# A two-layer perceiver on one core: who splits keys and values into half-precision parts, and the order inside a cross attention step

## The chip, the cores and the metric

The kernel runs on one core of a Trainium2 chip. The metric is the device time of one execution in microseconds (us), the median of several runs. A profiled execution gives the trace from which the rows below are read.

The engines: TensorE (PE; its weight loads are PEld) multiplies matrices, VectorE (DVE) and ScalarE (ACT) work on elements, GpSimd (POOL) also works on elements, SyncE (SP) issues DMA transfers. Each engine takes its own instructions in order and waits on semaphores for the others.

## The reference

The input is x, two batches of 64 tokens by 1024, and a context ctx of two batches of 1024 tokens by 1024. Six stages each add to x a function of the normalised x:

- layer 0 cross block: a graph network over neighbours in a space-filling order of the context's coordinates;
- layer 0 attention: 16 heads of 64, rotary positions, causal;
- layer 0 feed-forward: a base product and gated low-rank experts;
- layer 1 cross attention: 32 query heads of 128, 4 key and value heads, over context and the 64 tokens themselves:

```python
k = (hidden_states @ Wk).reshape(b, kv_len, N_KV_HEADS, HEAD_DIM)
v = (hidden_states @ Wv).reshape(b, kv_len, N_KV_HEADS, HEAD_DIM)
scores = jnp.einsum('bqhgd,bkhd->bhgqk', q, k) * scale
attn = jax.nn.softmax(scores.astype(jnp.float32), axis=-1).astype(q.dtype)
out = jnp.einsum('bhgqk,bkhd->bqhgd', attn, v)
```

- layer 1 self attention: 32 heads of 128;
- layer 1 routing: a mixture of expert biases.

## The kernel before

All 128 tokens (two batches of 64) lie on the 128 partitions. Every stage is written out by hand for each engine, in the order in which that engine is to run it, with semaphores between the engines. There is no planner: a queue's order is the order of its program text.

**Keys and values.** The projections of the context to keys and values are made while the graph network's preparations run, and stay in SBUF as 32-bit numbers: `keysT` (128 dimensions by head, batch and token) and `vals` (16 tiles of 128 tokens by 512). Cross attention multiplies in 16-bit numbers in three products, high by high, high by low and low by high. So each 32-bit tile of 512 columns is split in place into a high part (rounded to 16 bits) and a low part (what is left). `split_kv` (L584) does this on GpSimd, one tile in three operations: a cast to the scratch tile `kv_tmp` (L590), a subtraction that writes the low part (L592), and a copy of the high part (L594), each waiting for the one before by a semaphore. Tiles 0 to 15 are keys, 16 to 31 are values (`kv_tile`). GpSimd's order is: the power operation of a layer normalisation (`powers`, L530), tiles 0 to 11 (L597), the four normalisations of the first attention (`normalise`, L577, L581), a power, tiles 12 to 17 (L601), a power, tiles 18 to 31 (L603), a power, and the normalisations of the second attention. TensorE waits for all 32 tiles at L1112, ahead of the cross attention's scores.

**The first attention.** After `layer_norm(0)` (VectorE, L1869) TensorE projects aq, ak and av from the weight ring in chunks of 512 columns (L910); ScalarE copies the results (L1391). VectorE waits for the late constants (`late_in`, L1934; seven transfers that SP issues at L456) and makes the rotary step of aq, then of ak (L1941 to L1945), each as soon as its projections are there. TensorE turns aq and ak (L973). The attention then goes in four groups: scores (L986), mask and maximum (VectorE, `group_max`, L1899 to L1904), exponential (ScalarE, L1404), reciprocal (VectorE, L1908), normalisation (GpSimd, L581), a turn (TensorE, `group_turn`, L995, waiting for `g_norm`), its copy (ScalarE, L1412), and the outputs (L1009). Two buffers alternate over the groups, so the maximum of group n + 2 waits for the turn of group n. The map by ao0 and ao1 (L1041) follows in between.

**The weight ring.** Weights come in chunks of 2 MB, one after the other, into three slots (`ring`); SP issues the load of a chunk when TensorE has used the chunk three before it (L390). From base0 on each chunk is split into 16-bit parts: ScalarE writes the high part in four parts (L1377, `split_high`), VectorE the low parts (L1860, `split_low`), which TensorE takes part by part. The high parts of base, xq, xk and xv lie in `arena`, those of later chunks in the place of the keys. In the loop over xq0 to xq7 (TensorE L1107, ScalarE L1462, VectorE L1994) ScalarE copies the projection out (L1389) and then splits the chunk after next, VectorE writes the projection's low part (`project_low`, L1989 and L1991) and then that chunk's low part.

**The cross attention.** It runs over 32 tiles n, in a loop of 34 steps on each of TensorE (L1181), ScalarE (L1513) and VectorE (L2048). In step n TensorE does `x_out_turn(n - 2)` (turns the finished rows of tile n - 2, L1179, waiting for ScalarE's `t_row_ev`), `x_scores(n + 2)` (six products, L1124), `x_turn(n)` (nine transpositions of the probabilities in three groups, L1154) and `x_outputs(n - 1)` (27 products, L1168). ScalarE does `x_out(n - 2)` (the high part of the turned rows, L1502), `x_exp(n + 1)` (L1475, L1477), `x_turn_out(n)` (the high parts of the turned probabilities, L1487, L1490) and `x_rows_out(n - 1)` (scales and copies the rows, L1495). VectorE does `x_low(n - 2)` (the low part of the turned rows, L2046), `x_recip(n)` (L2017, L2020), `x_max(n + 2)` (the maximum over the scores, L2004, L2005) and `x_probs_low(n)` (L2039). The ninth transposition of `x_turn(n)`, which writes the PSUM bank that the turned rows of tile n - 2 also use, waits for that tile's low part:

```python
if j == 2 and n >= 2:
    pe.wait_ge(S["t_olo"], n - 1)
```

Two score banks alternate; `x_scores(n + 2)` waits for the exponential of tile n.

Of the kernel before, what the change touches and what calls it, by code (L numbers as in the profile page):

```python
# [13 lines left out]
F16 = mybir.dt.float16  # L14
I32 = mybir.dt.int32
U32 = mybir.dt.uint32
ALU = mybir.AluOpType
# [4 lines left out]
B, C, N = 2, 64, 1024  # L22
# [17 lines left out]
KV = N + C  # L40
CHUNK = 4096
SLOTS = 3
CTX_OPEN = 28
ARENA = 19616
# [16 lines left out]
XTILES = 32  # L61
# [9 lines left out]
def build(nc, a, out):  # L71
    ctx = ExitStack()
    with ctx:
# [13 lines left out]
        keysT = sb("keysT", [P, 4, B * KV], F32)  # L87
# [67 lines left out]
        def heads(ap, n):  # L155
# [64 lines left out]
        keys16 = keysT[:].bitcast(F16).rearrange("p h (b n) -> p h b n", b=B)  # L220
        vals16 = vals[:].bitcast(F16)
        kv_tmp = arena[:, ARENA - CHUNK - 256:ARENA - CHUNK].bitcast(F16)
        hTs = wlin[:].rearrange("p w l n -> p (w l n)").bitcast(F16).rearrange("p (z k n) -> p z k n", z=2, k=KT)
        blin = sb("blin", [P, 2], F32)
        wconv = [sb(f"wconv{l}", [P, OUTC[l]], F32) for l in range(2)]
# [37 lines left out]
                 "g_s g_masked g_max g_negmax g_exp g_recip g_norm g_t g_tev g_pv g_oev tail_ps tail_ev tail_max "  # L263
                 "t_s t_max t_exp t_t t_tev t_pv t_oev y0_ps y_ps x_half gate_max gate_exp gate_ready gateT_ps gateT_ev "
                 "route_max route_exp route_ready routeT_ps routeT_ev dchain "
                 "wide_hi wide_lo hT_hi hT_lo t_olo g_olo kv_hi kv_lo kv_split proj_lo t_plo t_recip t_row_ev t_ot").split()
        S = {n: sem(n) for n in names}
        scattered = [sem(f"scattered{r}") for r in range(RUNS)]
        g01_in = [sem(f"g01_in{b}") for b in range(B)]
# [251 lines left out]
        def _(pool):  # L521
# [62 lines left out]
            def split_kv(lo, hi):  # L584

                for i in range(lo, hi):
                    raw, low, high = kv_tile(i)
                    if i:
                        pool.wait_ge(S["kv_split"], i)
                    nc.gpsimd.tensor_copy(kv_tmp, raw).then_inc(S["kv_hi"], 1)  # L590
                    pool.wait_ge(S["kv_hi"], i + 1)
                    nc.gpsimd.tensor_tensor(low, raw, kv_tmp, ALU.subtract).then_inc(S["kv_lo"], 1)  # L592
                    pool.wait_ge(S["kv_lo"], i + 1)
                    nc.gpsimd.tensor_copy(high, kv_tmp).then_inc(S["kv_split"], 1)  # L594

            powers(3 + RUNS)
            split_kv(0, 12)  # L597
            for n in range(AGROUPS):
                normalise(n)
            powers(4 + RUNS)  # L600
            split_kv(12, 18)  # L601
            powers(5 + RUNS)
            split_kv(18, 32)  # L603
            powers(6 + RUNS)
            for n in range(AGROUPS, AGROUPS + SGROUPS):
                normalise(n)
# [63 lines left out]
        def _(pe):  # L670
# [438 lines left out]
            project_turned("xk")  # L1109
            project_split("xv")  # L1110
            pe.wait_ge(S["proj_lo"], len(LOWED))
            pe.wait_ge(S["kv_split"], 32)  # L1112

            def x_scores(n):
                b, h, g = n // 16, n // 4 % 4, n % 4
# [65 lines left out]
            for n in range(XTILES + 2):  # L1181
                if n == 0:
                    pe.wait_ge(S["tail_ev"], 4)
                if n >= 2:
                    x_out_turn(n - 2)
                if n + 2 < XTILES:
                    x_scores(n + 2)
                if n < XTILES:
                    x_turn(n)
                if 1 <= n <= XTILES:  # L1190
                    x_outputs(n - 1)
# [23 lines left out]
        def _(act):  # L1215
# [229 lines left out]
            for nm, dst in (("aq", aqT), ("ak", akT)):  # L1445
                turn_out(nm + "0", dst[:, 0:4, :])
                turn_out(nm + "1", dst[:, 4:8, :])
            groups(0, AGROUPS, 0.125, "av1", av[:, 512:N])
            split_high("base0")
            tokens_out(1)  # L1450
            split_high("base1")
# [59 lines left out]
                tail_out(c)  # L1511
            act.wait_ge(S["tail_ev"], 4)
            for n in range(XTILES + 2):  # L1513
                if n >= 2:
                    x_out(n - 2)
                if n + 1 < XTILES:
                    x_exp(n + 1)
                if n < XTILES:
                    x_turn_out(n)
                if 1 <= n <= XTILES:  # L1520
                    x_rows_out(n - 1)
                if 4 <= n < 4 + PARTS:
                    split_high("xo0", n - 4, n - 3)
# [26 lines left out]
        def _(dve):  # L1550
            chain = [0]

            def link(ins):

                chain[0] += 1
                ins.then_inc(S["vchain"], 1)
                dve.wait_ge(S["vchain"], chain[0])

            V = nc.vector
# [371 lines left out]

            layer_norm(0)

            dve.wait_ge(S["late_in"], LATE)  # L1934
            for i, v in enumerate((aq, ak)):
                dve.wait_ge(S["proj_ev"], 2 * i + 2)
                v4 = v.rearrange("p (h n t) -> p h n t", h=16, t=2)
                r4 = rot.rearrange("p (h n t) -> p h n t", h=16, t=2)
                s4 = sinn.rearrange("p (n t) -> p n t", t=2)
                for e in range(2):  # L1940
                    last = V.tensor_tensor(r4[:, :, :, e], v4[:, :, :, 1 - e], s4[:, :, e].unsqueeze(1).broadcast_to([P, 16, 32]), ALU.mult)  # L1941
                link(last)
                v3, r3 = heads(v, 64), heads(rot, 64)
                link(V.tensor_tensor(v3, v3, cosn.unsqueeze(1).broadcast_to([P, 16, 64]), ALU.mult))
                V.tensor_tensor(v3, v3, r3, ALU.add).then_inc(S["rope_ready"], 1)  # L1945
                dve.wait_ge(S["rope_ready"], i + 1)
# [99 lines left out]
                V.tensor_tensor(z[1], heads(x_bank[n % 2][:, 2 * P:3 * P], 64), z[0], ALU.subtract).then_inc(S["t_olo"], 1)  # L2046

            for n in range(XTILES + 2):  # L2048
                if n >= 2:
                    x_low(n - 2)  # L2050
                if n < XTILES:
                    x_recip(n)
                if n + 2 < XTILES:
                    x_max(n + 2)
                if n < XTILES:
                    x_probs_low(n)
                if 8 <= n < 8 + PARTS:
                    split_low("xo0", n - 8, n - 7)
# [119 lines left out]
```

## Time and profile before

| what | value |
|---|---|
| median of 3 runs | 1356.79 us (1353.72 to 1360.06) |
| profiled execution, own time | 1354.61 us |
| its span, first to last instruction | 1352.8 us |
| busy share of the span: PE, DVE, ACT, POOL | 82%, 71%, 50%, 37% |
| mean granted TensorE clock | 0.935 of full speed |
| chain that ended last, by engine | PE 46%, DVE 23%, issue 11%, ACT 7%, POOL 7%, DMA 5% |

The chain is followed back from the last instruction: at each step to what released it, or to the instruction before it on its engine. Times in the trace count from the start of the span. The transformer part, which the change touches, begins at about 770 us. A timeline row gives start, length, engine, line of the kernel, operation and what it writes and reads; consecutive instructions of one kind are merged (x4), and in brackets stands the engine's idle time ahead of it and what ended that. The granted clock (PEclk) is 1.00 at 2.4 GHz and 0.50 at 1.2 GHz.

### The profile page before, as it was taken

The numbers are of one execution on the slowest core, as the hardware profiler recorded it, in microseconds if no ns is written. First come the engines' busy times: TensorE is split into PE (matmuls) and PEld (weight loads), VectorE is DVE, ScalarE is ACT, GpSimd is POOL, SyncE is SP. The second block draws the span as 40 slices with busy tenths as digits, with TensorE's granted clock in tenths as the row PEclk, the third lists the DMA queues.
The fourth block names the chain that finished last, engine by engine and source line by source line (L and its number), as shares of the span: only waits on it lengthen the run. The fifth ranks groups of instructions, "written<-read, shape, count | busy, mean of one in ns | idle before, by whom it ended". The sixth has DMA issues, their size and how long they took to land.

```text
span 1352.8 us, 58480 instructions
## 1 busy us (share of the span) xinstructions
PE 1104.6 (82%) x26129; PEld 775.7 (57%) x26129; DVE 956.0 (71%) x2040; ACT 676.5 (50%) x1285; POOL 494.8 (37%) x478
## 2 busy tenths in 40 slices
PE   3999968787677767988999498777899989789786
PEld 1444434665566656776788244367567764587333
DVE  4589782786777666885998522889677767776664
ACT  0352122455344535675777104455577766566661
POOL 0274713684368424862443181689000000000100
PEclk9999989899788978998999799979999999899897
DMA  9020210001010101010001463647400007798450
GB/s 369 26 101 7 87 63 24 25 14 35 10 45 17 35 4 48 17 56 18 0 0 50 168 247 148 241 168 281 183 2 1 2 1 293 252 343 321 166 201 16
DMA packets 22774, 138.15 MB, mean 102 GB/s; under 512 B 4784, under 2 KB 9776, under 8 KB 15488
## 3 DMA queue, kind: packets, MB, share of 16 engines
q1 hardware_dynamic: 17328, 127.58, 25.9%
q0 software_dynamic: 5328, 8.95, 1.9%
q8 instruction: 79, 1.29, 0.4%
q14 instruction: 39, 0.32, 0.1%
HBM read 130.72 MB, written 5.80 MB: 101 GB/s over the span
## 4 chain that ended last, share of the span: by engine, by line
PE 46%; DVE 23%; issue 11%; ACT 7%; POOL 7%; DMA 5%; DVEq 0%; POOLq 0%; ACTq 0%
DVE ring L1860 7%; PE ps_s L768 7%; DMA ring<-in_wstream 4%; PE ps_pt L778 3%; PE ps_pt L790 3%; POOL sorted_d L482 3%; PE ps_s L1124 3%; POOL arena L517 2%; PE ps_pt L1154 2%; PE ps_o L1168 2%; PE ps_vh L1168 2%; DVE arena L1679 2%; PE ps_s L748 2%; PE ps_vh L635 2%; PE ps_o L910 2%
## 5 line engine op out<-in xcount | busy, mean ns | idle before, releaser
L1310 ACT ACTIVATE arena<-ps_s 128x512 f32<-128x512 f32 x264 | 153.1, 594 | 56.9 <-PE ps_s L768 55.7
L768 PE MATMUL ps_s<-wph,arena 64*30 64x64 f16 (+1 forms) x11264 | 169.4, 213 | 10.0 <-issue 9.4
L768 PEld LDWEIGHTS ps_s<-wph,arena 64*30 64x30 f16 x11264 | 143.4, 97 | 42.1 <-issue 39.4
L1860 DVE SCALAR_TENSOR_TENSOR ring<-ring,keysT 128x1024 f16<-128x1024 f32 x108 | 124.9, 1219 | 53.4 <-ACT keysT L1377 53.4
L482 POOL DMA_INDIRECT sorted_d<-arena,rowidx x128 | 128.3, 1002 | 33.6 <-issue 33.0
L517 POOL TENSOR_TENSOR arena<-ring 128x480 f16<-128x480 f32 (+1 forms) x88 | 91.2, 1058 | 101.7 <-DVE arena L1792 98.4
L517 POOL TENSOR_TENSOR arena<-arena 128x480 f16<-128x480 f32 (+1 forms) x88 | 91.7, 1062 | 90.2 <-DVE arena L1792 80.6
L530 POOL TENSOR_TENSOR small<-small 128x1 f32<-128x1 f32 (+1 forms) x11 | 6.1, 559 | 319.2 <-DVE small L1567 301.9
L1377 ACT ACTIVATE keysT<-ring 128x1024 f16<-128x1024 f32 x108 | 105.1, 1047 | 27.9 <-DMA ring<-in_wstream 27.9
L1330 ACT COPY arena<-ps_pt 128x256 f32<-128x256 f32 (+1 forms) x88 | 42.2, 479 | 118.4 <-PE ps_pt L790 118.3
L748 PE MATMUL ps_s<-arena 64*30 64x30 f16 x5632 | 68.0, 179 | 35.0 <-issue 26.4
L790 PE MATMUL ps_pt<-arena 128*30 128x64 f32 (+1 forms) x2816 | 88.2, 266 | 7.5 <-issue 6.4
L1860 DVE SCALAR_TENSOR_TENSOR ring<-ring,arena 128x1024 f16<-128x1024 f32 x52 | 81.3, 1617 | 13.2 <-ACT arena L1377 13.1
L1786 DVE TENSOR_REDUCE rsum<-arena 128x16 f32<-128x480 f32 x88 | 57.0, 648 | 46.8 <-ACT arena L1317 46.7
L778 PE MATMUL ps_pt<-ident,arena 128*128 128x128 f32 x352 | 63.1, 307 | 30.9 <-DVE arena L1792 24.8
L748 PEld LDWEIGHTS ps_s<-arena 64*30 64x30 f16 x5632 | 60.3, 90 | 41.6 <-issue 38.4
L790 PEld LDWEIGHTS ps_pt<-arena 128*30 128x30 f32 x2816 | 66.3, 117 | 11.9 <-issue 8.8
L1771 DVE TENSOR_REDUCE rmax<-ps_s 128x16 f32<-128x480 f32 x88 | 57.3, 651 | 22.2 <-PE ps_s L748 22.0
L1323 ACT COPY arena<-ps_pt 128x512 f32<-128x512 f32 x88 | 51.6, 586 | 42.4 <-PE ps_pt L778 41.0
L1776 DVE TENSOR_TENSOR arena<-ps_s,rmax 128x240 f32<-128x240 f32 x176 | 63.6, 403 | 9.7 <-DVE rmax L1771 0.5
L581 POOL TENSOR_TENSOR arena<-arena,gsum 128x512 f32<-128x512 f32 x12 | 12.5, 1039 | 158.4 <-DVE gsum L1908 158.4
L1679 DVE TENSOR_SCALAR_CACHE_REDUCE arena<-arena,key 128x1024 f16<-128x1024 f32 (+3 forms) x64 | 51.6, 806 | 26.2 <-DMA arena<-keys_d 26.2
(417 smaller groups left out, 2690.5 us busy)
## 6 DMA issues: line engine op xcount, KB each, us to landing
ring<-in_wstream SPq DMA_DIRECT2D x50, 2048.0 KB, 8.1
ring<-in_wstream SPq DMA_DIRECT2D x4, 1024.0 KB, 7.6
arena<-keys_d POOLq DMA_DIRECT2D x2, 2048.0 KB, 9.0
arena<-feat_d SPq DMA_DIRECT2D x10, 256.0 KB, 3.7
ring<-feat_d SPq DMA_DIRECT2D x10, 256.0 KB, 5.3
vals<-in_wstream SPq DMA_DIRECT2D x1, 2048.0 KB, 19.2
arena<-in_wstream SPq DMA_DIRECT2D x1, 2048.0 KB, 24.6
sorted_d<-arena,rowidx POOLq DMA_INDIRECT x128, 2.2
```

The costliest lines, as they stand in the source:

```text
L482: pool.indirect_dma_start(out=sorted_d[r], out_offset=bass.IndirectOffsetOnAxis(ap=rowidx[:, col:col + 1], axis=0), in_=fn[:, k, 64 * b:64 ...
L517: nc.gpsimd.tensor_tensor(dst[:, :, skip:HALF, :], win(r, lo + skip, HALF - skip), centre(r, lo + skip, HALF - skip), ALU.subtract).then_i ...
L748: mm = nc.tensor.matmul(ps_s[32 * j:32 * j + TROWS, 0, hb, c0:c0 + TROWS], xs, xs, start=False, stop=(g, k) == (3, 1), skip_group_check=True)
L768: mm = nc.tensor.matmul(bank[32 * qd:32 * qd + TROWS, jj * O:(jj + 1) * O], xt[q, par, k, TROWS * a:TROWS * (a + 1)], wph[layer][q, k, hl, :],
L778: mm = nc.tensor.transpose(pt_bank[:, P * g:P * (g + 1)], p_turn[:, par, g], ident[:])
L790: mm = nc.tensor.matmul(h_bank[32 * j:32 * j + TROWS, O * g:O * (g + 1)], pt_sb[:, c0:c0 + TROWS], y_sb[:, par, O * a:O * (a + 1)], start= ...
L1310: nc.scalar.activation(y_sb[:, u % 2, 512 * i:512 * i + 512], y_bank[i % 2], ACT.Copy, scale=1.0 / WSCALE)\
L1377: nc.scalar.activation(high[:, q], raw[:, q], ACT.Copy, scale=WSCALE).then_inc(S["wide_hi"], 1)
L1679: counted(V.tensor_scalar(spare(N - P * k), keyrow[:, m, P * k:N], mine, 0.0, ALU.is_lt, ALU.add, accum_out=cnt[:, 1, col:col + 1]))
L1771: V.tensor_reduce(top, s_ps, AX.X, ALU.max).then_inc(S["row_max"], 1)
L1776: sub = V.tensor_tensor(p_split[:, par, f, :, :, 0:TROWS], s_ps[:, f].rearrange("p (g h) n -> p g h n", h=2), top[:, f].rearrange("p (g h) ...
L1860: V.scalar_tensor_tensor(low[:, q], raw[:, q], WSCALE, high[:, q], ALU.mult, ALU.subtract)\
```

## The change

GpSimd splits tiles 0 to 15, the keys, all ahead of the first attention's normalisations, and no values. VectorE splits the values in four wide splits of four tiles each: two ahead of the rotary step of aq, after the wait for the late constants, and two ahead of that of ak. Each wide split is a cast of 2048 elements into a new scratch tile `kv_wide`, a subtraction and a copy; the operations wait for each other by semaphores, and each wide split for the one before. `kv_wide` lies where the high part of base0 will be, so ScalarE waits for the four wide splits ahead of `split_high("base0")`. TensorE waits for 16 tiles and four wide splits in the place of 32 tiles.

In a cross attention step TensorE does `x_scores(n + 2)` ahead of `x_out_turn(n - 2)`; ScalarE does `x_exp(n + 1)` ahead of `x_out(n - 2)`; VectorE does `x_recip(n)` and `x_max(n + 2)` ahead of `x_low(n - 2)`.

```diff
+        kv_wide = arena[:, ARENA - CHUNK:ARENA - CHUNK + 4 * 256].bitcast(F16).rearrange("p (c n) -> p c n", n=512)
...
             powers(3 + RUNS)
-            split_kv(0, 12)
+            split_kv(0, 16)
             for n in range(AGROUPS):
                 normalise(n)
             powers(4 + RUNS)
-            split_kv(12, 18)
             powers(5 + RUNS)
-            split_kv(18, 32)
             powers(6 + RUNS)
...
-            pe.wait_ge(S["kv_split"], 32)
+            pe.wait_ge(S["kv_split"], 16)
+            pe.wait_ge(S["kv_wide"], 4)
...
             for n in range(XTILES + 2):
                 if n == 0:
                     pe.wait_ge(S["tail_ev"], 4)
+                if n + 2 < XTILES:
+                    x_scores(n + 2)
                 if n >= 2:
                     x_out_turn(n - 2)
-                if n + 2 < XTILES:
-                    x_scores(n + 2)
                 if n < XTILES:
                     x_turn(n)
...
+            act.wait_ge(S["kv_wide"], 4)
             split_high("base0")
...
             for n in range(XTILES + 2):
+                if n + 1 < XTILES:
+                    x_exp(n + 1)
                 if n >= 2:
                     x_out(n - 2)
-                if n + 1 < XTILES:
-                    x_exp(n + 1)
                 if n < XTILES:
                     x_turn_out(n)
...
+            def split_wide(i):
+
+                if i < 4:
+                    raw, z = vals[:, 4 * i:4 * i + 4, :], vals16[:, 4 * i:4 * i + 4, :].rearrange("p c (z n) -> p c z n", z=2)
...
+                if i:
+                    dve.wait_ge(S["kv_wide"], i)
+                high = kv_wide[:, 0:raw.shape[1], :]
+                link(V.tensor_copy(high, raw))
+                link(V.tensor_tensor(z[:, :, 0, :], raw, high, ALU.subtract))
+                V.tensor_copy(z[:, :, 1, :], high).then_inc(S["kv_wide"], 1)
+
             dve.wait_ge(S["late_in"], LATE)
             for i, v in enumerate((aq, ak)):
+                for c in range(2 * i, 2 * i + 2):
+                    split_wide(c)
                 dve.wait_ge(S["proj_ev"], 2 * i + 2)
...
             for n in range(XTILES + 2):
-                if n >= 2:
-                    x_low(n - 2)
                 if n < XTILES:
                     x_recip(n)
                 if n + 2 < XTILES:
                     x_max(n + 2)
+                if n >= 2:
+                    x_low(n - 2)
                 if n < XTILES:
                     x_probs_low(n)
```

## Rows read from the trace of the kernel before

**Rows 1.** the page's chain of waits, line by line, whole span

```profile
DVE ring L1860 7%; PE ps_s L768 7%; DMA ring<-in_wstream 4%; PE ps_pt L778 3%; PE ps_pt L790 3%; POOL sorted_d L482 3%; PE ps_s L1124 3%; POOL arena L517 2%; PE ps_pt L1154 2%; PE ps_o L1168 2%; PE ps_vh L1168 2%; DVE arena L1679 2%; PE ps_s L748 2%; PE ps_vh L635 2%; PE ps_o L910 2%
```

**Rows 2.** timeline of SP's DMA queue: start, length (us), instruction

```profile
775.52 0.43 SPq L456 DMA_DIRECT2D arena<-in_bthr  x1
```

**Rows 3.** DMA issues by tile from 740 us: KB, us to landing

```profile
arena<-in_bthr SPq DMA_DIRECT2D x1, 0.5 KB, 5.1
```

**Rows 4.** VectorE's timeline: start, length (us), instruction, [idle before <- releaser]

```profile
793.98 2.26 DVE L1941 TENSOR_TENSOR arena<-arena 128x512 f32<-128x512 f32 x2 [16.57 <-ACT arena L1391]
```

**Rows 5.** GpSimd's timeline, 765 to 823

```profile
777.94 0.61 POOL L590 CAST arena<-keysT 128x512 f16<-128x512 f32 x1
...
793.46 0.61 POOL L590 CAST arena<-keysT 128x512 f16<-128x512 f32 x1
...
801.08 0.61 POOL L590 CAST arena<-keysT 128x512 f16<-128x512 f32 x1
...
821.76 1.04 POOL L581 TENSOR_TENSOR arena<-arena,gsum 128x512 f32<-128x512 f32 x1 [12.65 <-DVE gsum L1908]
```

**Rows 6.** groups by line and form, VectorE: count, busy us, mean ns, idle before

```profile
L1703 DVE CAST arena<-ring 128x2048 f16<-128x2048 f32 x2 | 2.4, 1219 | 0.0
```

**Rows 7.** VectorE's timeline, 856 to 950 and 1168

```profile
856.17 2.10 DVE L1889 TENSOR_SCALAR arena<-x,small 128x512 f32<-128x512 f32 x2 [0.67 <-POOL small L530]
...
861.59 6.42 DVE L1860 SCALAR_TENSOR_TENSOR ring<-ring,arena 128x1024 f16<-128x1024 f32 x4
...
872.04 7.37 DVE L1860 SCALAR_TENSOR_TENSOR ring<-ring,arena 128x1024 f16<-128x1024 f32 x4
...
948.52 4.61 DVE L1860 SCALAR_TENSOR_TENSOR ring<-ring,arena 128x1024 f16<-128x1024 f32 x4
...
1168.91 1.00 DVE L1889 TENSOR_SCALAR arena<-x,small 128x512 f32<-128x512 f32 x2 [0.66 <-POOL small L530]
```

**Rows 8.** GpSimd's timeline, 916 to 922

```profile
916.37 1.49 POOL L590 CAST arena<-vals 128x512 f16<-128x512 f32 x1
...
921.57 1.49 POOL L590 CAST arena<-vals 128x512 f16<-128x512 f32 x1
```

**Rows 9.** TensorE's timeline, 827 and 884

```profile
827.43 0.66 PE L995 MATMUL ps_pt<-ident,arena 128*128 128x128 f32 x4
...
884.15 1.12 PE L887 MATMUL ps_pt<-ident,arena 128*128 128x128 f32 x4 [8.81 <-DVE arena L1889]
```

**Rows 10.** one stretch: us; busy PE, PEld, DVE, ACT, POOL; PEclk; DMA

```profile
890.00:892.00 2.00, 2.00 (x22) 2.00 (x20) 2.00 (x2) 0.98 (x2) 1.92 (x1) 0.50 0.00 0
```

**Rows 11.** the chain of waits in order of time: start, length (us), what

```profile
904.55 6.97 DVE ring L1860 x4
...
926.89 6.75 DVE ring L1860 x4
...
1188.60 4.64 DVE ring L1860 x4
...
1208.65 4.64 DVE ring L1860 x4
```

**Rows 12.** timeline of all engines in one cross step, 1030 to 1037

```profile
1031.42 0.14 PEld L1179 LDWEIGHTS ps_o<-ident,arena 128*128 128x128 f32 x1 [0.63 <-ACT arena L1495]
...
1031.59 1.46 PE L1124 MATMUL ps_s<-keysT,arena 128*128 128x512 f16 x6
...
1032.08 0.29 DVE L2046 TENSOR_TENSOR arena<-ps_o,arena 128x128 f16<-128x128 f32 x1 [0.81 <-ACT arena L1502]
...
1033.08 1.22 DVE L2004 TENSOR_REDUCE xsum<-ps_s 128x1 f32<-128x1024 f32 x1 [0.44 <-PE ps_s L1124]
...
1033.75 0.27 PE L1154 MATMUL ps_o<-ident,arena 128*64 128x128 f32 x1
...
1034.47 1.28 DVE L2039 TENSOR_TENSOR arena<-ps_pt,arena 128x512 f16<-128x512 f32 x2
...
1036.09 0.14 PEld L1179 LDWEIGHTS ps_vh<-ident,arena 128*128 128x128 f32 x1 [0.63 <-ACT arena L1495]
```

More of the change, by code:

```diff
@@ L265, in build @@
                  "route_max route_exp route_ready routeT_ps routeT_ev dchain "
-                 "wide_hi wide_lo hT_hi hT_lo t_olo g_olo kv_hi kv_lo kv_split proj_lo t_plo t_recip t_row_ev t_ot").split()
+                 "wide_hi wide_lo hT_hi hT_lo t_olo g_olo kv_hi kv_lo kv_split kv_wide proj_lo t_plo t_recip t_row_ev t_ot").split()
         S = {n: sem(n) for n in names}
@@ L1932, in _ @@
             layer_norm(0)
+            def split_wide(i):
+                if i < 4:
+                    raw, z = vals[:, 4 * i:4 * i + 4, :], vals16[:, 4 * i:4 * i + 4, :].rearrange("p c (z n) -> p c z n", z=2)
+                else:
+                    h, b = divmod(i - 4, B)
+                    raw = keysT[:, h, b * KV:b * KV + N].rearrange("p (c n) -> p c n", n=512)
+                    z = keys16[:, h, b, 0:2 * N].rearrange("p (c z n) -> p c z n", z=2, n=512)
+                if i:
[4 more added lines that the diff above has]
+                V.tensor_copy(z[:, :, 1, :], high).then_inc(S["kv_wide"], 1)
             dve.wait_ge(S["late_in"], LATE)
             for i, v in enumerate((aq, ak)):
+                for c in range(2 * i, 2 * i + 2):
+                    split_wide(c)
                 dve.wait_ge(S["proj_ev"], 2 * i + 2)
```

## The prediction

> **What bounds the kernel now.** I began with the page's chain of waits: no one engine holds the end, and the conversion of weights on VectorE (L1860) is its largest entry with TensorE's small products [rows 1]. So the change is read stage by stage, in three places.
>
> First, VectorE's and GpSimd's timelines from the start of the transformer part, around 775 us. VectorE stands idle 16.6 us before the first rotary step, whose input the projections give at 793.98 [rows 4]. GpSimd splits keys and values there: tiles 2 to 7 take 793.46 - 777.94 = 15.52 us, 2.59 each, but tiles 8 to 10, beside VectorE's rotary step, are 7.62 us for two [rows 5]. After twelve tiles GpSimd waits for its first normalise at 821.76; TensorE turns that tile at 827.43 [rows 5, 9].
>
> Second, the stretch 856 to 958, where weights are converted for base, xq, xk and xv. L1860 takes 6.75 to 6.97 us for four parts while GpSimd splits values [rows 11]; once GpSimd has ended the same line with the same tiles takes 4.61, and in the later sq stretch 4.64 [rows 7, 11]. GpSimd shows the reverse: one tile from 916.37 to 921.57, 5.20 us against 2.59 [rows 5, 8]. The two engines take turns. The weight chain pays for it: three chunks take 926.89 - 904.55 = 22.3 us there, and 1208.65 - 1188.60 = 20.05 in the sq stretch, where the stream and TensorE set the pace [rows 11].
>
> Third, one cross attention step on all engines. Steps repeat every 4.67 us: the turn back starts at 1036.09, the step before it at 1031.42, and its weight load has waited 0.63 us for ScalarE's row copy [rows 12]. That wait is TensorE's only one in a step.
>
> **The change, part by part.** Durations are from the profiled execution: span 1352.8, own time 1354.61, so 1.8 us lie around the span; it is 2.2 below the median of the three runs, 1356.79.
>
> *Part A, the first attention.* VectorE gets four wide splits, two ahead of each rotary step, each a cast, a subtraction and a copy of 2048 elements. The cast is 1.22 (L1703). The subtraction has two inputs, as L1860, which takes 4.64 / 4 = 1.16 for 1024 elements: 2.32 [rows 6, 11]. No row shows a copy from 16 to 16 bits; its bounds are nothing and the cast's 1.22, the nearest row, which I take. Alone a wide split is 4.8 us. Beside GpSimd an operation gains (6.75 - 4.64) / 4 = 0.53 us [rows 11], so 6.4. They wait for the late constants: the last is issued at 775.52 and lands 5.1 later, 780.6 [rows 2, 3]. Two end at 793.4, just ahead of 793.98: covered. The second two push the second rotary step back some 5 us, and the turn of ak by about 2; both vanish behind what follows.
>
> The Trainium skill, "VectorE: DVE Perf Modes", section "The perf-mode tier table", gives 0.69 us for a copy of 2048 16-bit elements. By it VectorE would have 4 x 0.53 = 2.1 us less to do, and the sum below would be about 2 us lower; no row here shows it.
>
> GpSimd now splits sixteen tiles ahead of its first normalise. Sixteen alone end at 775.35 + 16 x 2.59 = 816.8 (the start is 777.94 less one tile). The two rotary steps cost 7.62 - 5.18 = 2.4 each: 4.9 more. In the 6.4 us of a wide split GpSimd gets one tile through, three operations against three, as at L1860; alone it would do 2.47. So each costs 1.47 x 2.59 = 3.8, four 15.2. It ends at 836.9; the normalise, 1.04 [rows 5], at 837.9. The first turn, 827.43 before, starts at 838.0: **+10.5 us**. Behind that wait stand TensorE's third and later groups, ao0 and ao1, and through `g_t` VectorE's third maximum; the second normalise is queued behind the first on GpSimd. None has other work to run, so the delay reaches base0. Nothing that moves issues a transfer, and SP's order stays; GpSimd's later power operations find its queue empty. Bounds: nothing, if GpSimd does its four extra tiles inside the 12.6 us that it idled; 20, if it gets no tile through during the splits. Turns are what the trace shows [rows 8, 11].
>
> TensorE then idles over 9 us there. It idles 8.81 before 884.15 today, and 0.50 is the granted clock in 890 to 892, still [rows 9, 10]. Part B shortens that later gap to about 4 us. I set the two against each other at nothing, plus or minus 4.
>
> *Part B, base to xv.* GpSimd has nothing to do there. The normalisation pair L1889 falls from 2.10 to 1.00, base1's conversion from 6.42 to 4.64, xq0's from 7.37 to 4.64, and the next pair again by 1.1 [rows 7, 11]. These stand behind each other through the gate's small operations up to the normalised tokens of 884.15: -1.1 - 1.8 - 2.7 - 1.1 = -6.7. TensorE's base maps, which move by 1.1 only, end at 875.34 (884.15 less 8.81) - 1.1 = 874.2, about where xq0's conversion then ends, so little is given back. From xq1 to xv nine chunks go from 22.3 / 3 = 7.45 to 20.05 / 3 = 6.68 each: -6.9. VectorE alone could go to 4.64 plus its low parts; the slots of the weight ring hold it, as in sq. Sum **-13.4**, bounds -7 (the stream gives nothing) and -18. The removed wait of TensorE for 32 tiles was never late: GpSimd's last tile falls before 946, the xk and xv products after it.
>
> *Part C, the cross steps.* TensorE issues scores before the turn back, so the row copy hides behind them: -0.63 a step. But VectorE now does x_max(n+2) before x_low(n-2), and TensorE's ninth transposition in x_turn(n) waits for that low part (t_olo, L1148); x_outputs(n-1) is queued behind it. From the start of the scores: x_max starts 1033.08 - 1031.59 = 1.49 later; the next VectorE operation starts 1034.47 - 1033.08 = 1.39 after that; x_low takes 0.29: 3.17, and 0.05 to reach TensorE. The ninth transposition, 1033.75 - 1031.59 = 2.16 after the scores today, would be ready 0.17 later, at 2.33, with the turn back between; it waits to 3.22. From it to the end of issue of the outputs is 1036.09 - 0.63 - 1033.75 = 1.71 [rows 12]. A step is 4.93 us, +0.26. It holds where both the low part and a later maximum exist, n = 2 to 29: 28 x 0.26 = **+7.3**. The exponential that now stands ahead of ScalarE's low copy, and xo0's four conversions, may add 2 more; left to the range. Bounds: -17.6 (28 x 0.63, no new wait) and +12.
>
> Sum: 10.5 - 13.4 + 7.3 = +4.4: 1359.0 against the profiled time, 1361.2 against the median. I take **1360**. Part A may be overpriced by the copy, part C underpriced.
>
> **The rivals.**
> *Cold TensorE (slower).* The granted clock stays at 1.2 GHz after the new gap for as long as after 884.15, some 8 us by [rows 9, 10]; at half rate they lose 4 us, and the shorter gap in part B still falls. 1364. For: the gap is as long, and work after it is sparse. Against: ao0 is dense. It decides once the clock is below 1 for over 5 us after the first turn. The Trainium skill, "TensorE: Matmul & The Clock Gate", part 1, has idle time halve the clock; the 0.50 agrees.
> *GpSimd is in time (faster).* If wide splits hold it back by under 1 us each, the first turn keeps its place: part A is 0, the time 1349 to 1351. For: 12.6 us of idle. Against: 5.20 against 2.59 [rows 5, 8].
> *The step loses its wait (faster).* If x_low reaches TensorE before the ninth transposition, part C is -17.6: 1335. Against: VectorE's order, which can't deliver before the maximum.
> *The change does not do what it says.* L1860's 6.75 could belong to the addresses in arena and not to GpSimd; then B is 0 and the time 1373. Against: 4.61 on the same tiles after GpSimd's end [rows 7].
>
> **How the numbers follow.** Forecast 0.52, its own range 1354 to 1367 by the clock, the copy and part C's extra; cold TensorE 0.20; GpSimd in time 0.13; no new wait 0.10; no port 0.05. The range 1346 to 1370 leaves out the no-wait case, most of the no-port case and some tails. A measurement of this kernel can tell about 0.5%, 6.8 us. Faster: 0.10 and half of 0.13, 0.17. Slower: most of the cold case 0.16, no-port 0.05, a third of the forecast, 0.17: 0.38. Same: 0.45. The forecast is no measurable change, leaning to slower.
>
> **What would show it.** After: GpSimd's sixteenth tile ends near 837 and the first group turn waits for it; L1860 in xq at 4.6 for four parts and three chunks near 20 us; cross steps at 4.93 with TensorE waiting for x_low before the ninth transposition, and no wait before the turn back. It is wrong if the first turn starts before 832, if xq keeps 7.4 a chunk, or if steps are under 4.67.

## The result, and the profile after

| what | before | after |
|---|---|---|
| median of 8 runs each | 1357.89 us (1350.74 to 1361.78) | 1367.14 us (1363.03 to 1373.63) |
| profiled execution, own time | 1354.61 us | 1363.03 us |
| its span | 1352.8 us | 1361.2 us |
| mean granted TensorE clock | 0.935 | 0.932 |

The ratio is 1.0089, with a 95% interval of 1.0062 to 1.0116: slower by about 12 us (the two medians stand 9.25 us apart), more than the 0.5% that can be told from no change. The forecast was 1360 in a range of 1346 to 1370, so the time lies inside the range, and of the three chances the one for slower (0.38) came true, not the likeliest (same, 0.45).

The line numbers have shifted, by eighteen at most: the low part of the weights is now L1861, the pair of the normalisation L1890, the first group turn L994, the low part of the turned rows L2064, the maximum in a cross step L2022. The page's chain of waits, whole span, by engine and by line:

```profile
PE 42%; DVE 22%; POOL 11%; issue 11%; ACT 7%; DMA 6%; DVEq 0%; POOLq 0%; ACTq 0%
PE ps_s L767 7%; DMA ring<-in_wstream 5%; DVE ring L1861 4%; PE ps_pt L777 3%; PE ps_pt L789 3%; POOL sorted_d L483 3%; PE ps_s L1124 3%; DVE xsum L2022 2%; POOL arena L518 2%; PE ps_o L1168 2%; PE ps_vh L1168 2%; PE ps_s L747 2%; POOL keysT L593 2%; DVE arena L1680 2%; PE ps_vh L634 2%
```

Against [rows 1] three changes matter here. VectorE's L1861 fell from 7% to 4% of the span: the gain that the change was expected to bring is there. GpSimd's share of the chain grew from 7% to 11%, with the key split (L593) as a new entry. And `xsum`, the maximum of the cross steps (L2022), stands in the list with 2%; it did not before. GpSimd is busy for less of the span (37% before, 32% now), VectorE for about as much (71% and 70%), and the kernel is slower.

Where the time went, by stages. All start at GpSimd's power operation of the normalisation ahead of the first attention (774.72 us before, 771.60 after; the code ahead of it is the same, and the 3.1 us between the two executions are not counted).

| from, to | before | after | difference | predicted |
|---|---|---|---|---|
| power operation to first group turn | 52.71 | 60.40 | +7.7 | +10.5 |
| to base's power operation | 28.15 | 30.14 | +2.0 | 0 (clock, ±4) |
| to xq's power operation | 27.13 | 22.60 | -4.5 | -6.7 |
| to the low part of xv | 75.99 | 68.54 | -7.4 | -6.9 |
| to the last turn back of the cross steps | 157.12 | 171.67 | +14.6 | +7.3 |
| to the end of the span | 236.98 | 236.25 | -0.7 | 0 |
| sum | 578.08 | 589.60 | +11.5 | +4.4 |

The predicted rows add to +4.2, not +4.4: the two terms of part B make -13.6, where the prediction writes -13.4. Parts A and B all but cancel (-2.3 with the clock, against a predicted -2.9), and the loss is the cross steps, at twice the price that was put on them.

**Part A.** GpSimd's timeline, 780 to 833; then VectorE's, 777 to 785; then TensorE's, 813 to 887:

```profile
780.18 2.56 POOL L595 COPY keysT<-arena 128x512 f16<-128x512 f16 x1
...
830.33 0.61 POOL L595 COPY keysT<-arena 128x512 f16<-128x512 f16 x1
830.90 2.04 POOL L582 TENSOR_TENSOR arena<-arena,gsum 128x512 f32<-128x512 f32 x2
```

```profile
777.64 1.47 DVE L1946 CAST arena<-vals 128x2048 f16<-128x2048 f32 x1 [3.35 <-DMA arena<-in_bthr]
779.15 3.12 DVE L1947 TENSOR_TENSOR vals<-vals,arena 128x2048 f16<-128x2048 f32 x1
782.31 0.98 DVE L1948 COPY vals<-arena 128x2048 f16<-128x2048 f16 x1
783.32 1.52 DVE L1946 CAST arena<-vals 128x2048 f16<-128x2048 f32 x1
```

```profile
813.78 1.09 PE L972 MATMUL ps_pt<-ident,arena 128*128 128x128 f32 x8 [2.16 <-DVE arena L1963]
...
832.00 1.12 PE L994 MATMUL ps_pt<-ident,arena 128*128 128x128 f32 x4 [2.94 <-POOL arena L582]
...
885.93 1.54 PE L886 MATMUL ps_pt<-ident,arena 128*128 128x128 f32 x8 [3.75 <-DVE arena L1890]
```

A wide split takes 783.32 - 777.64 = 5.7 us; GpSimd's copy, 0.61 alone, takes 2.56 when it waits behind VectorE's subtraction. GpSimd no longer idles 12.65 us ahead of its first normalise [rows 5]: its sixteenth tile ends at 830.94 and the normalise follows at once. TensorE turns at 832.00, having waited 2.94 us, where the turn of before had no wait [rows 9]. So 2.9 of the +7.7 us are the wait for the sixteenth tile. Of the rest, 1.8 stand in the turn of ak, which waits for the later rotary step (42.2 us after the power operation, 40.4 before), and 3.0 between the two turns: 832.00 - 2.94 - 813.78 = 15.3 us of TensorE's own time, which was 12.3 before (experiments 4 and 8 show why).

The granted clock around these waits (us; busy PE, PEld, DVE, ACT, POOL; PEclk; DMA share; GB/s):

```profile
817.00:820.00 3.00, 3.00 (x14) 2.23 (x12) 2.15 (x4) 0.02 (x1) 2.73 (x5) 0.50 0.21 87
...
832.00:836.00 4.00, 4.00 (x17) 3.45 (x18) 1.55 (x3) 1.71 (x7) 0.94 (x1) 0.50 0.46 197
836.00:840.00 4.00, 3.33 (x15) 2.59 (x14) 1.73 (x4) 1.87 (x7) 1.04 (x1) 0.50 0.00 0
840.00:844.00 4.00, 3.01 (x18) 2.11 (x17) 0.18 (x1) 2.77 (x11) 1.04 (x1) 0.74 0.01 4
...
866.00:870.00 4.00, 4.00 (x19) 3.37 (x18) 3.40 (x4) 4.00 (x6) 0.00 (x0) 0.57 0.24 100
...
888.00:892.00 4.00, 3.82 (x37) 3.85 (x38) 3.62 (x4) 3.88 (x5) 0.00 (x0) 0.50 0.00 0
```

The clock is at 0.50, 1.2 GHz, behind the turn of ak, and again for some 10 us after the late first turn. Before, it was 1.00 from 812 us to base's power operation, and the stretch from the first turn to that operation 2.0 us shorter. The gap ahead of xq shrank from 8.81 to 3.75 us, and the clock behind it is 0.50 all the same, as in [rows 10].

**Part B.** VectorE's timeline, 862 to 882, the first of TensorE's base maps, then the chain of waits in order of time through xq (start, length, what):

```profile
862.73 1.00 DVE L1890 TENSOR_SCALAR arena<-x,small 128x512 f32<-128x512 f32 x2 [0.68 <-POOL small L531]
...
867.89 4.63 DVE L1861 SCALAR_TENSOR_TENSOR ring<-ring,arena 128x1024 f16<-128x1024 f32 x4
...
876.08 4.62 DVE L1861 SCALAR_TENSOR_TENSOR ring<-ring,arena 128x1024 f16<-128x1024 f32 x4
881.36 0.69 DVE L1879 SCALAR_TENSOR_TENSOR x<-ps_vh,x 128x512 f32<-128x512 f32 x1 [0.65 <-PE ps_vh L1102]
```

```profile
869.00 0.80 PE L1092 MATMUL ps_vh<-arena,wlin 128*128 128x512 f16 x2
```

```profile
896.16 8.22 DMA ring<-in_wstream
905.49 4.64 DVE ring L1861 x4
916.70 7.79 DMA ring<-in_wstream
925.60 4.64 DVE ring L1861 x4
```

All three terms have their predicted sizes (1.00, 4.63, 4.62 against 2.10, 6.42, 7.37 in [rows 7]). But VectorE, early now, waits 0.65 us for TensorE's base maps (L1092 to L1102). In xq three chunks take 925.60 - 905.49 = 20.1 us, as in sq [rows 11], and the weight transfers have come onto the chain between the conversions.

**Part C.** One cross step in the chain of waits (two pieces of issue under 0.04 us and the second operation of the maximum, 0.21, left out), then from the timelines of all engines:

```profile
1031.66 1.42 PE ps_s L1124 x6
...
1033.10 1.23 DVE xsum L2022
...
1034.57 0.21 DVE arena L2064
1034.78 0.14 issue
1034.92 0.27 PE ps_o L1154
1035.19 1.61 PE ps_vh L1168 x27
1036.80 1.42 PE ps_s L1124 x6
```

```profile
1031.59 1.47 PE L1124 MATMUL ps_s<-keysT,arena 128*128 128x512 f16 x6
...
1033.39 0.26 ACT L1503 CAST arena<-ps_o 128x128 f16<-128x128 f32 x1
...
1034.49 0.28 DVE L2064 TENSOR_TENSOR arena<-ps_o,arena 128x128 f16<-128x128 f32 x1
...
1034.92 0.27 PE L1154 MATMUL ps_o<-ident,arena 128*64 128x128 f32 x1 [0.87 <-DVE arena L2064]
```

The chain is a closed loop: scores, maximum, low part, ninth transposition, outputs, scores. The high part is written by 1033.65 (L1503), but its low part starts only at 1034.49, since VectorE is in the maximum. From the scores of one step to those of the next it is 1036.80 - 1031.66 = 5.14 us against 4.67 [rows 12]: 28 x 0.47 = 13.2 of the 14.6. The four steps beside xo0's conversions take 5.28, and the last one with a turn back, n = 30, 4.36 instead of 3.76; those two make up most of the rest.

### The profile page after: what moved, and what is told of

The parts are those of the page before. It is cut to its first block, busy times and chain, and to the rows that moved or that the text cites. A ratio compares the mean times of both kernels' runs of the same rounds, so it can differ in the third digit from the quotient of the medians.

```text
span 1361.2 us, 58444 instructions
## 1 busy us (share of the span) xinstructions
PE 1113.0 (82%) x26129; PEld 777.2 (57%) x26129; DVE 958.0 (70%) x2052; ACT 674.9 (50%) x1285; POOL 438.0 (32%) x430
## 4 chain that ended last, share of the span: by engine, by line
PE 42%; DVE 22%; POOL 11%; issue 11%; ACT 7%; DMA 6%; DVEq 0%; POOLq 0%; ACTq 0%
PE ps_s L767 7%; DMA ring<-in_wstream 5%; DVE ring L1861 4%; PE ps_pt L777 3%; PE ps_pt L789 3%; POOL sorted_d L483 3%; PE ps_s L1124 3%; DVE xsum L2022 2%; POOL arena L518 2%; PE ps_o L1168 2%; PE ps_vh L1168 2%; PE ps_s L747 2%; POOL keysT L593 2%; DVE arena L1680 2%; PE ps_vh L634 2%
## 5 line engine op out<-in xcount | busy, mean ns | idle before, releaser
L1861 DVE SCALAR_TENSOR_TENSOR ring<-ring,keysT 128x1024 f16<-128x1024 f32 x108 | 124.9, 1220 | 53.6 <-ACT keysT L1377 53.6
L1330 ACT COPY arena<-ps_pt 128x256 f32<-128x256 f32 (+1 forms) x88 | 42.2, 480 | 120.0 <-PE ps_pt L789 120.0
L1861 DVE SCALAR_TENSOR_TENSOR ring<-ring,arena 128x1024 f16<-128x1024 f32 x52 | 60.4, 1219 | 22.9 <-ACT arena L1377 22.8
L1323 ACT COPY arena<-ps_pt 128x512 f32<-128x512 f32 x88 | 51.6, 587 | 40.4 <-PE ps_pt L777 38.9
L777 PEld LDWEIGHTS ps_pt<-ident,arena 128*128 128x128 f32 x352 | 41.0, 153 | 43.5 <-issue 24.7
```

Source lines behind the costliest of these rows:

```text
L777: mm = nc.tensor.transpose(pt_bank[:, P * g:P * (g + 1)], p_turn[:, par, g], ident[:])
L1861: V.scalar_tensor_tensor(low[:, q], raw[:, q], WSCALE, high[:, q], ALU.mult, ALU.subtract)\
```

## The experiments

All are compared with the kernel before, in five rounds, but for the last, which is one execution. The three stages in the table are counted as above: A from the power operation to the first group turn, B from there to the low part of xv, C the cross steps. What follows C, code that no kernel changes, took 236.0 to 240.7 us; that spread is not explained here.

| kernel | A | B | C | ratio |
|---|---|---|---|---|
| before | 52.7 | 131.3 | 157.1 | 1 |
| after | 60.4 | 121.3 | 171.7 | 1.0089 |
| cross order alone | 53.1 | 131.7 | 171.7 | 1.0110 |
| splits alone | 60.4 | 120.3 | 157.1 | 0.9990 |
| low part ahead of maximum | 60.4 | 119.6 | 152.5 | 0.9944 |
| four key tiles later | 56.7 | 121.2 | 171.7 | 1.0069 |
| TensorE's order alone moved | 60.4 | 120.2 | 144.4 | 0.9886 |
| the same, four key tiles later | 57.7 | 120.6 | 144.4 | 0.9853 |
| the same, wide splits spread | 52.9 | 118.5 | 144.4 | 0.9820 |
| no value split | 53.8 | 120.4 | 171.7 | - |

**1. The cross order alone.** The kernel before with the three reorderings of the cross step and nothing else:

```diff
-                if n >= 2:
-                    x_out_turn(n - 2)
                 if n + 2 < XTILES:
                     x_scores(n + 2)
+                if n >= 2:
+                    x_out_turn(n - 2)
...
-                if n >= 2:
-                    x_out(n - 2)
                 if n + 1 < XTILES:
                     x_exp(n + 1)
+                if n >= 2:
+                    x_out(n - 2)
...
-                if n >= 2:
-                    x_low(n - 2)
                 if n < XTILES:
                     x_recip(n)
                 if n + 2 < XTILES:
                     x_max(n + 2)
+                if n >= 2:
+                    x_low(n - 2)
```

> The kernel before with the new order of the cross steps alone, splits as before. Theory (the ninth transposition waits for the low part that stands behind the maximum): a step is 5.14 us as in the changed kernel's trace instead of 4.67, 28 steps, so +13 us against the kernel before, ratio 1.010. Rival (the loss lies in the first attention, GpSimd's sixteen tiles, and the order is about free): within 3 us of the kernel before.

Measured: 1369.8 us, ratio 1.011 (1.0074 to 1.0146). C is 171.7, exactly that of the changed kernel; A and B are those of before. The whole loss, and a little more, is the reordering.

**2. The splits alone.** The changed kernel with the diff above undone.

> The changed splits alone, cross steps in the old order. Theory: the delay of the first attention and the gain from base to xv nearly cancel; cross attention starts about 2 us earlier than before, so -2 us, ratio 0.998 to 1.000, and steps are 4.67. Rival (the splits carry the loss): +9 us or more.

Measured: 1352.61 us, ratio 0.999 (0.9963 to 1.0016). A and B are as in the changed kernel, C is as before. The two halves multiply to 0.999 x 1.011 = 1.010, inside the interval of the whole change: the two show no influence on each other.

**3. The low part ahead of the maximum.** If the maximum is what the ninth transposition waits for, VectorE's order alone should mend it:

```diff
                 if n < XTILES:
                     x_recip(n)
+                if n >= 2:
+                    x_low(n - 2)
                 if n + 2 < XTILES:
                     x_max(n + 2)
-                if n >= 2:
-                    x_low(n - 2)
```

> The changed kernel with one move: VectorE's low part of the turned rows ahead of the next maximum, TensorE and ScalarE in the new order. Theory (only that order on VectorE makes the new wait): the low part starts when ScalarE's copy ends, 2.1 us after the scores, the ninth transposition stands at 2.5, a step is 4.3 us; 28 x 0.84 = 23 us less than the changed kernel, about 1343, 11 to 14 us under the kernel before. Rival (ScalarE's exponential ahead of the copy or the PSUM bank holds it anyway): a step stays at 4.9 or more.

Measured: 1347.57 us, ratio 0.9944 (0.992 to 0.9968). C falls by 19.1 us and a usual step is 4.34: the mechanism holds. The size was missed in part, since the steps beside xo0 stay at 5.28. One of them in ScalarE's and VectorE's timelines, and behind it VectorE in a usual step:

```profile
988.35 1.05 ACT L1377 ACTIVATE arena<-ring 128x1024 f16<-128x1024 f32 x1
989.29 1.11 ACT L1476 ACTIVATE arena<-ps_s,xsum 128x1024 f32<-128x1024 f32 x1
...
991.01 0.29 DVE L2064 TENSOR_TENSOR arena<-ps_o,arena 128x128 f16<-128x128 f32 x1 [1.96 <-ACT arena L1503]
...
1031.98 0.29 DVE L2064 TENSOR_TENSOR arena<-ps_vh,arena 128x128 f16<-128x128 f32 x1 [1.01 <-ACT arena L1503]
```

There a conversion of 1.05 us and the exponential of 1.11 us stand ahead of ScalarE's copy, so VectorE waits 1.96 us instead of 1.01: what is late next is ScalarE's order, which the change had also turned.

This run also shows the stage from base to xq with TensorE's clock at 1.00 from 839 to 883 us. The first base map, then VectorE behind xq0's conversion:

```profile
867.40 0.59 PE L1092 MATMUL ps_vh<-arena,wlin 128*128 128x512 f16 x2
```

```profile
880.49 0.69 DVE L1879 SCALAR_TENSOR_TENSOR x<-ps_vh,x 128x512 f32<-128x512 f32 x1
```

The base maps start 4.6 us after base's power operation (862.83), not 6.9, VectorE has no wait for them, and the stage to xq's power operation takes 21.0 us, not 22.6.

**4. Four key tiles later.** In the changed kernel GpSimd splits twelve tiles, normalises, and then splits the last four:

```diff
-            split_kv(0, 16)
+            split_kv(0, 12)
             for n in range(AGROUPS):
                 normalise(n)
+            split_kv(12, 16)
             powers(4 + RUNS)
```

> The changed kernel with GpSimd's last four key tiles behind the first attention's normalisations, where it idles. Theory (sixteen tiles hold the first normalise): GpSimd ends twelve tiles 10 us earlier, the first group turn no longer waits for it and follows the scores of the third group, 3 us earlier, and TensorE's clock does not fall there: 3 to 6 us less than the changed kernel. Rival (the delay comes from VectorE's later rotary step): the first turn stays where it is and the time is the changed kernel's within 1 us.

Measured: 1363.72 us, ratio 1.0069 (1.0045 to 1.0092), by the ratios some 2.7 us below the changed kernel, a little less than the 3 to 6 expected; the two intervals overlap, and it is the traces that tell the kernels apart. The first turn comes 3.7 us sooner and B keeps its length. The four tiles do hold the turn; the other 4 us of A stay. Where they lie, TensorE's timeline and one window show:

```profile
814.75 1.31 PE L973 MATMUL ps_pt<-ident,arena 128*128 128x128 f32 x8 [1.96 <-DVE arena L1964]
...
829.90 0.66 PE L995 MATMUL ps_pt<-ident,arena 128*128 128x128 f32 x4
```

```profile
817.90:820.90 3.00, 3.00 (x15) 2.26 (x14) 1.92 (x4) 0.33 (x2) 2.79 (x4) 0.50 0.27 115
```

The turn of ak, which waits for the rotary step that two wide splits hold back, stands 41.5 us after the power operation, 1.1 later than before; from it to the first group turn TensorE, at 0.50 for some 7 us, takes 15.15 us instead of 12.32, without a wait for GpSimd. The clock had been expected not to fall here.

**5. TensorE's order alone moved.** The changed splits; in the cross step only TensorE's reordering stays, ScalarE and VectorE go back to their order of before:

```diff
                 if n >= 2:
+                    x_out(n - 2)
+                if n + 1 < XTILES:
                     x_exp(n + 1)
...
+                if n >= 2:
+                    x_low(n - 2)
                 if n < XTILES:
                     x_recip(n)
```

> The changed splits, and of the cross steps' new order TensorE's move alone: ScalarE's copy ahead of the exponential and VectorE's low part ahead of the maximum, as before. Theory (both of the other moves stand in the way of the low part): the copy starts 1.7 us after the scores, the low part ends by 2.3, the ninth transposition has no wait, a step is TensorE's own 4.1 us: 29 us less than the changed kernel and 16 us less than the splits alone, about 1338. Rival (ScalarE, which now idles for the turn back, becomes the bound): a step is 4.35 or more, and the time is no better than with the low part ahead of the maximum.

Measured: 1340.13 us, ratio 0.9886 (0.9862 to 0.991). A step, from the timelines:

```profile
1032.51 1.47 PE L1124 MATMUL ps_s<-keysT,arena 128*128 128x512 f16 x6
...
1034.13 0.27 ACT L1503 CAST arena<-ps_vh 128x128 f16<-128x128 f32 x1 [0.85 <-PE ps_vh L1179]
...
1034.42 0.29 DVE L2064 TENSOR_TENSOR arena<-ps_vh,arena 128x128 f16<-128x128 f32 x1 [0.67 <-ACT arena L1503]
...
1034.86 0.30 PE L1154 MATMUL ps_vh<-ident,arena 128*128 128x128 f32 x1
...
1036.71 0.60 PE L1124 MATMUL ps_s<-keysT,arena 128*128 128x512 f16 x2
```

ScalarE and VectorE stand ready when the turn back ends (their idle times end with it), the low part is done by 1034.71, and the ninth transposition has no wait of its own. A step is 4.20 us, 0.47 under that of before, and C 12.7 us under. The rival, that ScalarE becomes the bound and a step is 4.35 or more, falls.

**6. The same, with four key tiles later** (the edit of 4).

> The run with only TensorE moved, and four key tiles behind the first attention's normalisations. Theory: the first group turn moves from 60.4 us after the first normalisation's power operation to 56.6, as it did with that edit alone; 3 us less than without it. Rival (the gain is lost in the weight stream again): within 1 us.

Measured: 1335.32 us, ratio 0.9853 (0.9827 to 0.9879); 1335.32 against 1340.13 is 4.8 us, or 4.5 by the ratios, more than the 3 expected; the intervals overlap. A is 2.7 us shorter and C the same; the rest is not accounted for.

**7. The same, with the wide splits spread.** Only two wide splits stand ahead of the first rotary step; the third comes after both, the fourth after the first group's reciprocal, where VectorE waits for TensorE anyway:

```diff
-                for c in range(2 * i, 2 * i + 2):
-                    split_wide(c)
+                if i == 0:
+                    split_wide(0)
+                    split_wide(1)
                 dve.wait_ge(S["proj_ev"], 2 * i + 2)
...
+            split_wide(2)
             groups(0, AGROUPS, causal, 0.125)
...
                 group_recip(lo)
+                if lo == 0:
+                    split_wide(3)
```

> As the run before, but only two wide splits stand ahead of the first rotary step; the third stands behind the second rotary step and the fourth behind the first group's reciprocal, where VectorE idles. Theory (the remaining delay is the second rotary step's, held back by two wide splits): the second rotary step starts when its projection is there, the first group turn 52.7 to 53.5 us after the power operation, as in the kernel before, 3 to 4 us less. Rival (GpSimd still holds the normalise): the turn stays at 56.

Measured: 1330.21 us, ratio 0.982 (0.9791 to 0.9848): 24 us faster by the ratio than the kernel before and the fastest of all ten. From the timelines of GpSimd, VectorE and TensorE, 819 to 825, and the granted clock from there to base:

```profile
819.40 1.93 POOL L582 TENSOR_TENSOR arena<-arena,gsum 128x512 f32<-128x512 f32 x1 [2.00 <-DVE gsum L1910]
...
823.51 0.69 DVE L1951 COPY vals<-arena 128x2048 f16<-128x2048 f16 x1
...
824.35 0.66 PE L995 MATMUL ps_pt<-ident,arena 128*128 128x128 f32 x4
```

```profile
818.00:852.00 34.00, 27.39 (x107) 14.58 (x105) 16.70 (x24) 14.88 (x43) 14.53 (x16) 1.00 0.39 132
```

The turn has no wait and comes at 52.9 us, as before; GpSimd waits for VectorE again, not TensorE for GpSimd; the clock stays at 1.00, and base's power operation follows the turn by 28.14 us against 28.15 before. The turn of ak now waits 0.38 us, as before, and the clock stays at 1.00 behind it too: both parts of what was left of A in experiment 4 are gone. B shows its gain undiminished: -12.7.

**8. No value split.** Sixteen key tiles ahead of the normalisations as in the change, but no wide split: the values' parts are left out, ScalarE writes zeros in their place and releases the waits that hung on the splits.

> The changed kernel without the wide splits: ScalarE writes zeros in the place of the values, in its idle time; the values' split is left out. GpSimd keeps its sixteen tiles. Theory (turns of the two engines hold GpSimd, not the count of sixteen): GpSimd ends 47 us after the power operation, the first turn stands at 52.7 to 53.5 as in the kernel before. Rival (sixteen tiles are too many by themselves): the turn stays at 57 or later.

Measured: 1354.8 us. The end of GpSimd's timeline ahead of the first turn:

```profile
816.67 0.61 POOL L595 COPY keysT<-arena 128x512 f16<-128x512 f16 x1
818.62 1.04 POOL L582 TENSOR_TENSOR arena<-arena,gsum 128x512 f32<-128x512 f32 x1 [1.33 <-DVE gsum L1911]
```

The sixteenth tile ends 47.0 us after the power operation, 12.3 sooner than in the changed kernel, and the normalise waits for VectorE. Sixteen tiles alone are in time; it is taking turns with the wide splits that makes them late. The first turn stands at 53.8 us, 1.1 later than before, and that is there from TensorE's first projection on, which takes 9.13 us instead of 8.01, with the clock at 0.50 for longer; its turn of ak is then as late as in experiment 4, 41.5 us, but waits only 0.38 us, and with the clock at 1.00 behind it the first group turn follows 12.33 us later. TensorE has the waits of before in this stage, 2.00 us ahead of one group's outputs among them, and yet its clock falls here (TensorE's timeline, then one window, of the kernel without value split):

```profile
832.84 1.97 PE L1008 MATMUL ps_o<-arena 128*64 128x128 f32 x8 [2.00 <-ACT arena L1412]
```

```profile
833.00:836.00 3.00, 3.00 (x13) 2.65 (x14) 0.00 (x0) 0.69 (x2) 0.00 (x0) 0.50 0.03 5
```

In the kernel before the same products took 1.09 us behind the same 2.00, at 1.00. From the turn to base's power operation it was 29.69 here.

## Why the prediction was right or wrong

**Part A, predicted +10.5, measured +7.7.** The mechanism held: one GpSimd tile per wide split, the turn behind the sixteenth tile. The term that was mis-sized is the wide split: 5.7 us, not 6.4, so each holds GpSimd by 5.7 - 2.59 = 3.1 us, not 3.8. Four are 12.4, which experiment 8 measures as 12.3. Most of the difference is the copy: taken at 1.22 + 0.53 = 1.75 beside GpSimd, it is 0.98 there, and 0.69 alone in experiment 7. That is the figure that the Trainium skill, "VectorE: DVE Perf Modes", section "The perf-mode tier table", gave for it; the sum by it, 2 us lower, would have been nearer. The rotary steps' extra, predicted 4.9, is what is left of 830.94 - 772.11 - 16 x 2.59 - 12.4 = 5.0. But the prediction let TensorE idle over 9 us ahead of the turn, and the later turn of ak vanish behind what follows; the idle time was 2.94. Without the sixteenth tile's wait, experiment 4 still has 4 us of A: 1.1 in the turn of ak and 2.8 of TensorE at the lower clock behind it, which experiment 8, with its turn of ak as late but the clock at 1.00, does not have. So the wide splits delay the turn in two ways, through GpSimd and through the rotary step with the clock behind it, and the sum had only the first.

**The clock, predicted nothing, measured +2.0.** A clock that fell at the late turn was to cost what the shortened later gap gave back. It did cost, but the later gap gave little: 3.75 us of idle were followed by 0.50 as 8.81 had been. The rival of a cold TensorE therefore came true by its own condition (below 1 for over 5 us; it was some 10), at half its price of 4. The price is shown by all ten kernels: the stretch from the turn to base's power operation took 28.14 to 28.15 us in the three whose clock stayed at 1.00 (before, experiments 1 and 7), and 28.6 to 31.5 in the seven whose clock fell. That the late turn is the cause is not shown: in experiments 4, 6 and 8, whose turn had no wait for GpSimd, the clock fell a little later, behind the 2.00 us that the kernel before has too.

**Part B, predicted -13.4, measured -11.9.** Up to the normalised tokens -4.5 instead of -6.7. VectorE's terms were right; what failed is that the base maps would move by 1.1 and end about with xq0's conversion. They start 869.00 - 862.14 = 6.9 us after base's power operation, no sooner than before, and VectorE waits for them; the chain of waits runs through TensorE's L1092 there. Behind it is the clock again, which the prediction left out of this stage: it is 0.57 in 866 to 870, with TensorE busy throughout. In experiment 3, at 1.00, the maps move by 2.2, the wait is gone and the stage gives -6.1. In the eight kernels whose GpSimd splits no values, the stage takes 21.0 us where the clock stays at 1.00 (experiment 3), 21.8 where it is at 0.50 for about 3 us (2 and 8), and 22.4 to 22.7 where it is so for about 7 (the change, 4 to 7). In xq to xv it was -7.4 against -6.9, right with its reason, the slots of the weight ring: the transfers came onto the chain. The rival that L1860's length belonged to addresses falls: the same tiles take 4.63 in every kernel whose GpSimd splits no values.

**Part C, predicted +7.3, measured +14.6: the term that turned "no measurable change" into slower.** The mechanism, maximum ahead of low part ahead of ninth transposition, is the loop that the chain shows, and experiments 1, 3 and 5 confirm it. Up to the end of the low part the sum was right within 0.02 (3.17 forecast, 1034.78 - 1031.59 = 3.19). Two short terms were not: from there to TensorE 0.14 instead of 0.05, and from the ninth transposition to the next scores 1.81 instead of 1.71. The 1.71 had been read where TensorE did not wait for VectorE, and for the 0.05 the prediction shows no row. With the 0.02 they make 0.21 a step, 28 x 0.21 = 5.9 us, more than the +4.4 of the whole sum. The rest, some 1.4 us, is mostly xo0's four steps, which the prediction named and left to the range, and the end of the loop, which it did not name. The +14.6 also lies beyond the upper bound of +12 that it gave for this part.

**The range.** That 1367.14 lies between 1346 and 1370 owes something to luck: part A came 2.8 us cheaper than its term, for another mixture of causes than the one in the sum, while part C came 7.3 dearer. With part A at its price the time would have stood at the edge of the range.

**The rivals.** GpSimd in time: wrong with the wide splits where the change has them, true in experiments 7 and 8. The step loses its wait: wrong for the change, true for TensorE's reordering alone, which gives -12.7 where the rival's price was -17.6. A step there is 4.20; 4.67 - 0.63 would be 4.04, and where the 0.16 goes was not followed. The prediction gave this case 0.10 because VectorE's order forbade it; the runs show that VectorE's and ScalarE's new order was all that stood against it.

## What to carry to other kernels

When a loop of several engines is reordered, follow the data through each engine's queue: to move one engine's work behind other work hid a wait here, and to move its two followers as well built a longer one, 27 us apart in the same stage (144.4 against 171.7). A small price that recurs is to be read where the instruction really waits for that engine: 0.1 us on each of two terms, 28 times, decided between "no change" and "slower". Work put into another engine's idle time is free only if it doesn't stretch what a third engine waits for: up to base, the same four wide splits cost 7 us ahead of the rotary steps (90.5 against 83.5 without them) and nothing when spread, with four key tiles moved back (81.0 against 80.9 before).

## What the runs showed of the hardware that was not expected

- The granted clock fell to 0.50 after shorter gaps than the 8.81 us known from before: in 817 to 820 behind a wait of 2.16 us, in 832 to 840 behind one of 2.94, in 888 to 892 behind one of 3.75, and in the kernel before in 859 to 862 behind one of 3.49. At the turn of ak all ten agree: 0.50 behind waits of 1.82 to 2.56 us (six kernels), 1.00 behind 0.38 (the kernel before, experiments 1, 7 and 8). But elsewhere the length of the wait alone doesn't tell: behind the same 2.00 us it stayed at 1.00 in three kernels and fell in three others (experiments 4, 6 and 8). What decides between them stays open.
- A copy or cast with one source on VectorE also takes turns with GpSimd. The copy of 2048 16-bit elements took 0.69 us where GpSimd's operation of that time had ended and 0.98 beside it (1.53 in experiment 4, whose subtraction is shorter by as much, 2.58 instead of 3.12). The Trainium skill, "SBUF — State Buffer", section "Who interferes with whom", has the first comer hold the shared ports for its whole instruction; the trace agrees, and shows what length means: GpSimd's copy of 512 columns waits out a long subtraction, 2.56 us against 0.61, where behind L1860's 1024 elements an operation of it took 1.49 [rows 8].
